# A state-space scan on one core: the root mean square made per token, positions added by TensorE, one input spread moved, separators left out of two products

**Profile.** How to read it: one execution, slowest core, us unless ns; L and a number is a source line. 1 busy time by engine, 2 the same in 40 slices (tenths; PEclk the granted TensorE clock), 3 DMA queues, 4 the chain that set the end, 5 groups by cost and what they waited for, 6 DMA issues and landing times.

```text
span 618.1 us, 8609 instructions
## 1 busy us (share of the span) xinstructions
PE 494.9 (80%) x2595; PEld 343.8 (56%) x2595; DVE 500.9 (81%) x937; ACT 292.2 (47%) x536; POOL 182.4 (30%) x193
## 2 busy tenths in 40 slices
PE   7777877777888867786466366969999999999995
PEld 5533333333434423342122033669999999999994
DVE  2457999999999999999989848487777777787783
ACT  1557476565764657646762132423334343343341
POOL 0022453434434344343555641101111111110100
PEclk9887789998789899889567555979999999999998
DMA  6144380823708246093462130000000000000000
GB/s 200 52 119 132 96 215 14 223 75 101 208 12 226 71 97 153 13 211 124 105 147 97 37 103 0 1 1 7 6 13 6 6 13 6 6 13 6 12 8 13
DMA packets 17448, 45.56 MB, mean 74 GB/s; under 512 B 2801, under 2 KB 6993, under 8 KB 17431
## 3 DMA queue, kind: packets, MB, share of 16 engines
q1 hardware_dynamic: 16503, 45.03, 27.5%
q10 hardware_dynamic: 928, 0.33, 0.2%
HBM read 41.76 MB, written 3.59 MB: 73 GB/s over the span
## 4 chain that ended last, share of the span: by engine, by line
PE 49%; DVE 19%; issue 15%; ACT 6%; DMA 5%; POOL 3%; SPq 1%; DVEq 1%; POOLq 0%; ACTq 0%
PE psum L549 22%; PE psum L577 6%; DVE ch L992 6%; DVE h L982 4%; DVE v L964 3%; PE psum L328 3%; DMA abar<-lnd_rows 3%; PE psum L360 2%; PE psum L560 2%; PE psum L400 2%; ACT L609 2%; DMA raw_rest<-in_w_rest_dram 1%; ACT ze L609 1%; DMA patch_sb<-in_patches_dram 1%; PE psum L521 1%
## 5 line engine op out<-in xcount | busy, mean ns | idle before, releaser
L794 POOL TENSOR_TENSOR vsum<-v 128x888 f32<-128x888 f32 x63 | 105.0, 1667 | 184.2 <-DVE h L982 159.6
L982 DVE TENSOR_TENSOR_SCAN h<-abar,vsum 128x888 f32<-128x888 f32 x64 | 135.5, 2117 | 3.7
L609 ACT ACTIVATE abar<-abar,decay_bias 128x288 f32<-128x288 f32 x186 | 85.6, 526 | 64.8 <-DMA abar<-lnd_rows 64.8
L360 PE MATMUL psum<-u,spread 32*128 32x296 f32 x384 | 54.9, 504 | 52.3 <-DVE v L964 49.1
L964 DVE TENSOR_TENSOR v<-psum,b_rows 128x888 f32<-128x888 f32 x64 | 67.9, 1060 | 8.8 <-PE psum L360 8.8
L609 ACT ACTIVATE h<-psum 128x576 f32<-128x576 f32 x54 | 35.2, 651 | 77.7 <-PE psum L549 77.7
L360 PEld LDWEIGHTS psum<-u,spread 32*128 32x128 f32 x384 | 21.6, 201 | 85.9 <-DVE v L964 75.6
L400 PE MATMUL psum<-ch,gather 128*32 128x296 f32 x384 | 51.5, 482 | 21.2 <-DVE ch L992 21.2
L992 DVE TENSOR_TENSOR ch<-h,psum 128x888 f32<-128x888 f32 x64 | 68.3, 1068 | 0.1
L328 PE MATMUL psum<-patch_sb,w_tok_sb 128*128 128x296 f32 x192 | 64.8, 472 | 0.7 <-DMA patch_sb<-in_patches_dram 0.7
L1185 DVE TENSOR_TENSOR prod<-psum,h 128x576 f32<-128x576 f32 x54 | 40.9, 758 | 20.0 <-ACT h L609 20.0
(11 more groups left out here) (199 smaller groups left out, 851.1 us busy)
## 6 DMA issues: line engine op xcount, KB each, us to landing
abar<-lnd_rows SPq DMA_DIRECT2D x62, 444.0 KB, 8.2
patch_sb<-in_patches_dram SPq DMA_DIRECT2D x7, 888.0 KB, 10.9
lnd_rows<-lnd SPq DMA_DIRECT2D x48, 37.0 KB
raw_low<-in_w_low_dram SPq DMA_DIRECT2D x3, 576.0 KB
raw_tail<-in_w_tail_dram SPq DMA_DIRECT2D x3, 576.0 KB
out_dram<-ot SPq DMA_DIRECT2D x18, 96.0 KB, 1.6
raw_rest<-in_w_rest_dram SPq DMA_DIRECT2D x3, 297.0 KB
patch_sb<-in_patches_dram SPq DMA_DIRECT2D x2, 444.0 KB, 5.6
```

Source lines behind the costliest of these rows:

```text
L360: mm = nc.tensor.matmul(bank(i, 128, W), spread[rows, q, :], u[rows, par, k * W:(k + 1) * W], start=True, stop=True, tile_position=(r * 32 ...
L609: i = nc.scalar.activation(out, in_, f, **kw)
L794: nc.gpsimd.tensor_tensor(vsum[:, m % 2], v[:, m % 2, 0:3 * W], v[:, m % 2, 1:3 * W + 1], ALU.add).then_inc(s_vs, 1)
L982: V.tensor_tensor_scan(f3(h[:, :, :]), f3(abar[:, m % AB]), vsum[:, m % 2], 0.0, ALU.mult, ALU.add).then_inc(s_h, 1)
```

**Starting point.**

| | before |
|---|---|
| median of 3 runs | 620.33 us (619.48 to 621.53) |
| the profiled execution: its time, its span | 619.89 us, 618.1 us |
| PE busy | 494.9 us (80%) |
| DVE busy | 500.9 us (81%) |
| ACT busy | 292.2 us (47%) |
| POOL busy | 182.4 us (30%) |
| mean granted clock of TensorE | 0.886 |

**Task.**

```python
out = einsum('bnd,de->bne', patches, W) + b + pos_emb            # embedding
B_sel, C_sel = (x @ W_bc)[..., :n], (x @ W_bc)[..., n:]
delta = softplus(x @ W_dt @ W_dtp + b_dt)
delta = delta * rsqrt(mean(delta * delta, axis=-1) + 1e-06) * rms_scale
delta = soft_clamp(delta, 0.0001, 10.0)                          # center + half_range * tanh(...)
half = 0.5 * delta[..., None] * A
A_bar = (1.0 + half) / (1.0 - half)
B_bar = sqrt(delta[..., None]) * B_sel[:, :, None, :] / (1.0 - half)
x_in = 0.5 * (x + x_prev)
# h[t] = A_bar[t] * h[t-1] + B_bar[t] * x_in[t]
y = sum(C_sel[:, :, None, :] * h, axis=-1) + D_param * x
```

**Change tried.** Squares are summed by PE with the squares as stationary operand, so that a token's mean square lies on a partition (3 columns instead of 296). ACT scales it and adds the epsilon, POOL takes the power of -0.5, ACT puts the result on the diagonals of three identities, and PE spreads them over all rows with a product by ones; one DVE product applies it. The channel's scale moves into the following tanh. The refinement of the root by DVE falls away. The positions become the last product of each embedding sum on PE, and ACT copies the result, where DVE added them. The spread of u for step 3 of the next octet stands ahead of the last `add_states` of an octet and no longer behind the next octet's C product. v, ch, and the two PE products that read or feed them leave the separator columns out, and the pieces of the embedding and the next octet's softplus sum stand in other steps.

```diff
+                    nc.tensor.matmul(bank(7 - half, 128, W), w_tok_sb[:, c, half * 128:half * 128 + 128],
+                                     patch_sb[:, par, c, :], start=(c == 0), stop=False)
                     if c == KC - 1:
-                        mm.then_inc(s_emb, 1)
+                        if not after and half == 0:
+                            pe.wait_ge(s_id, 16)
+                            pe.wait_ge(s_setup, 1)
+                        nc.tensor.matmul(images(bank(7 - half, 128, W)), id_sb[:, :],
+                                         pos_sb[:, half, :].unsqueeze(1).to_broadcast([128, OCT, SLOT]), start=False,
+                                         stop=True).then_inc(s_emb, 1)
...
-                    nc.tensor.matmul(bank(6, 128, W), ones_sb[:, :], ze[:, 0, :], start=True, stop=False)
-                    nc.tensor.matmul(bank(6, 128, W), half_ones[:, :], ze[:, 1, :], start=False,
-                                     stop=True).then_inc(s_ms, 1)
+                    for i in range(MS):
+                        nc.tensor.matmul(bank(6, 128, 1, i), ze_all[:, i * 128:(i + 1) * 128], ones_sb[:, 0:1],
+                                         start=True, stop=False)
+                        mm = nc.tensor.matmul(bank(6, 128, 1, i), ze_all[:, W + i * 128:W + (i + 1) * 128],
+                                              half_ones[:, 0:1], start=False, stop=True)
+                    mm.then_inc(s_ms, 1)
+                if part == 5:
+                    pe.wait_ge(s_diag, x + 1)
+                    for i in range(MS):
+                        n = min(128, W - i * 128)
+                        mm = nc.tensor.matmul(bank(6, 128, n, RS_AT + i * 128), ones_sb[:, :], rs_diag[:, i, 0:n],
+                                              start=True, stop=True)
+                    mm.then_inc(s_rsb, 1)
...
-                    mm = nc.tensor.matmul(bank(i, 128, W), spread[rows, q, :], u[rows, par, k * W:(k + 1) * W],
+                    mm = nc.tensor.matmul(images(bank(i, 128, W))[:, :, 1:], spread[rows, q, :],
+                                          images(u[rows, par, k * W:(k + 1) * W])[:, :, 1:],
...
-                    mm = nc.tensor.matmul(psum[r * 32:r * 32 + 32, b, 0:W], gather[:, q, :], ch[:, m % 2, i, :],
+                    mm = nc.tensor.matmul(images(psum[r * 32:r * 32 + 32, b, 0:W])[:, :, 1:], gather[:, q, :],
+                                          images(ch[:, m % 2, i, :])[:, :, 1:],
...
-                    if m + AHEAD < STEPS or next_states:
+                    if m and (m + AHEAD < STEPS or next_states):
...
+                    pe.wait_ge(s_v, (o + 1) * STEPS + AHEAD)
+                    spread_u(1 - par, AHEAD)
...
-            PROJECT_A, PROJECT_B = {1: 2, 2: 3}, {}
-            EMBED_A, EMBED_B = {4: (3, 5), 5: (7, 9), 6: (10, 12)}, {3: (0, 3), 4: (5, 7), 5: (9, 10)}
+            PROJECT_A, PROJECT_B = {1: 2, 2: 3}, {3: 5}
+            EMBED_A, EMBED_B = {4: (4, 5), 5: (6, 8), 6: (10, 12)}, {2: (0, 2), 3: (2, 4), 4: (5, 6), 5: (8, 10)}
...
+            def tokens(x, par, k):
+                act.wait_ge(s_emb, x * 2 + k + 1)
+                fn(xt[:, par, k, :], psum[:, 7 - k, 0:W], ACT.Copy, s_xt)
...
+                    fn(idle[0:1, 14:15], clamp_bias[0:1, 0:1], ACT.Tanh)
                     act.wait_ge(s_ms, x + 1)
-
-                    fn(rt[:, :], psum[:, 6, 0:W], ACT.Ln, s_msact, scale=1.0 / D, bias=ms_eps[:, 0:1])
-                    act.wait_ge(s_msact, x * 2 + 1)
-                    fn(rs[:, :], rt[:, :], ACT.Exp, s_msact, scale=-0.5)
+                    fn(ms[:, :], psum[:, 6, 0:MS], ACT.Identity, s_msact, scale=1.0 / D, bias=ms_eps[:, 0:1])
+                if part == 3:
+                    if behind:
+                        act.wait_ge(s_rsb, x)
+                    act.wait_ge(s_rs, x + 1)
+                    for i in range(MS):
+                        n = min(128, W - i * 128)
+                        d = fn(rs_diag[:, i, 0:n], id_sb[:, 0:n], ACT.Identity, scale=rs[:, i:i + 1])
+                    d.then_inc(s_diag, 1)
                 if part == 4:
 
-                    act.wait_ge(s_rms, x * 5 + 5)
-                    fn(zr[:, :, :], dl[:, :, :], ACT.Tanh, s_tanh, scale=1.0 / HALF, bias=clamp_bias[:, 0:1])
-                    act.wait_ge(s_tanh, x + 1)
+                    act.wait_ge(s_rms, x + 1)
+                    for k in range(2):
+                        fn(zr[:, k, :], dl[:, k, :], ACT.Tanh, s_tanh, scale=rms_scale[:, k:k + 1],
+                           bias=clamp_bias[:, 0:1])
+                    act.wait_ge(s_tanh, x * 2 + 2)
...
+            TOKENS_AT = {5: 0, 6: 1}
...
+            def root(x):
+                pool.wait_ge(s_msact, x + 1)
+                nc.gpsimd.tensor_tensor(rs[:, :], ms[:, :], minus_half[:, 0:1].to_broadcast([128, MS]),
+                                        ALU.pow).then_inc(s_rs, 1)
...
+                    if next_states and m == 2:
+                        root(o + 1)
...
-                    dve.wait_ge(s_msact, x * 2 + 2)
-                    V.scalar_tensor_tensor(out=rt[:, :], in0=rs[:, :], scalar=-0.5 / D, in1=rs[:, :],
-                                           op0=ALU.mult, op1=ALU.mult).then_inc(s_rms, 1)
-                    dve.wait_ge(s_rms, x * 5 + 1)
-                    V.scalar_tensor_tensor(out=rt[:, :], in0=psum[:, 6, 0:W], scalar=1e-6 * D, in1=rt[:, :],
-                                           op0=ALU.add, op1=ALU.mult).then_inc(s_rms, 1)
-                if part == 4:
-                    dve.wait_ge(s_rms, x * 5 + 2)
-                    V.scalar_tensor_tensor(out=rs[:, :], in0=rt[:, :], scalar=1.5, in1=rs[:, :],
-                                           op0=ALU.add, op1=ALU.mult).then_inc(s_rms, 1)
-                    dve.wait_ge(s_rms, x * 5 + 3)
-                    for k in range(2):
-                        V.scalar_tensor_tensor(out=dl[:, k, :], in0=dl[:, k, :],
-                                               scalar=vec[:, V_RMS + k:V_RMS + k + 1], in1=rs[:, :],
-                                               op0=ALU.mult, op1=ALU.mult).then_inc(s_rms, 1)
-            def w3(ap):
-                return ap.rearrange("p (i w) -> p i w", w=W)
+                    dve.wait_ge(s_rsb, x + 1)
+                    V.tensor_tensor(dl[:, :, :], dl[:, :, :], psum[:, 6, RS_AT:RS_AT + W].unsqueeze(1).to_broadcast([128, 2, W]),
+                                    ALU.mult).then_inc(s_rms, 1)
...
-                V.tensor_tensor(w3(v[:, m % 2, 0:3 * W]), psum[:, 0:3, 0:W],
-                                b_rows[:, par, 0:W].unsqueeze(1).to_broadcast([128, 3, W]), ALU.mult).then_inc(s_v, 1)
+                V.tensor_tensor(tokens_of(v[:, m % 2, 0:3 * W]),
+                                psum[:, 0:3, 0:W].rearrange("p i (n s) -> p i n s", s=SLOT)[:, :, :, 1:],
+                                images(b_rows[:, par, 0:W])[:, :, 1:].unsqueeze(1)
+                                .to_broadcast([128, 3, OCT, PATCHES]), ALU.mult).then_inc(s_v, 1)
...
+                    if next_states and m == 3:
+                        states(o + 1, 1 - par, 6)
...
-                    V.tensor_tensor(ch[:, m % 2], h[:, :, :], psum[:, 3, 0:W].unsqueeze(1).to_broadcast([128, 3, W]),
-                                    ALU.mult).then_inc(s_ch, 1)
+                    V.tensor_tensor(tokens_of(f3(ch[:, m % 2])), tokens_of(f3(h[:, :, :])),
+                                    images(psum[:, 3, 0:W])[:, :, 1:].unsqueeze(1)
+                                    .to_broadcast([128, 3, OCT, PATCHES]), ALU.mult).then_inc(s_ch, 1)
...
-            STATES_AT = {1: (1,), 2: (6, 4)}
```

More of the change, by code:

```diff
@@ L48 @@
 PIECES = 2 * GRP
+MS = -(-W // 128)
+RS_AT = 8
 V_ALOW, V_AHIGH, V_BDT, V_RMS, V_D, V_TB, V_BIAS, V_TAIL, V_N = 0, 16, 24, 26, 28, 30, 32, 33, 34
@@ L103, in vit_tower @@
         clamp_bias = sb("clamp_bias", [128, 1])
+        rms_scale = sb("rms_scale", [128, 2])
         idle = sb("idle", [1, 16])
@@ L122, in vit_tower @@
         zr = scan_sb("zr", [128, 2, W])
-        ze = scan_sb("ze", [128, 2, W])
+        ze_all = scan_sb("ze", [128, W + MS * 128])
+        ze = ze_all[:, 0:2 * W].rearrange("p (k w) -> p k w", w=W)
         dl = scan_sb("dl", [128, 2, W])
-        rt = scan_sb("rt", [128, W])
-        rs = scan_sb("rs", [128, W])
+        ms = scan_sb("ms", [128, MS])
+        rs = scan_sb("rs", [128, MS])
+        rs_diag = scan_sb("rs_diag", [128, MS, 128])
         lnd = scan_sb("lnd", [128, 2, 2, W])
@@ L201, in vit_tower @@
         s_w0, s_w3 = sem("token_first_in"), sem("token_weights_in")
+        s_id = sem("identity_in")
         s_w1, s_w2, s_patch = sem("weights1_in"), sem("weights2_in"), [sem("patch_in0"), sem("patch_in1")]
@@ L222, in vit_tower @@
         s_ms, s_msact, s_rms = sem("meansq_product"), sem("meansq_act"), sem("rms_vec")
+        s_rs, s_diag, s_rsb = sem("rms_power"), sem("rms_diagonal"), sem("rms_over_rows")
```

(98 more changed lines are left out.)

**Predicted.** DVE was taken to pace the scan stage (36.9 of 38.5 us per octet). Root 14.4, u's spread about 5, position sums 2.4 and columns 3.7 us, together about 25, less 2, gave 597 us, 592 to 607 in 8 of 10 cases.

**Effect.** The kernel now needs 1.2% more time.

The changed kernel took 628.45 us (625.8 to 630.14, 4 runs) against 620.71 us: a ratio of 1.0123, 95% interval 1.0082 to 1.0163. It is slower, though DVE is busy for 11 us less.

A forecast was written before the change was run, and what follows sets the result against it.

The forecast's parts named there:

- the refinement's 2.76 us: Scan stage, between ch and the next scan: without the root's refinement the gap shrinks from 3.96 to 1.20 us per octet.
- one product of about 0.71 us per octet: The product replacing the refinement covers 592 columns, estimated from 1.06 us for 888; net gain 2.05 us per octet.
- 2 us in all taken back: Deduction for the root's path over five engine changes, PE's added products and spread, and less time for rows by DMA.
- the first octet about cancels: In the first octet the shorter refinement and the extra hand-offs were to about cancel.
- The other terms, about 11 us: Scan stage: earlier spread of u about 5 us, twelve position sums off DVE 2.4 us, 24 columns left out 3.7 us.
- 0.029 forecast: Leaving out 24 of 888 columns saves 0.029 us in each of 128 products of about 1.06 us, 3.7 us.
- The strongest way to the other side: Late diagonals stall DVE in step 3 and PE's later spreads; four-dimensional v and ch run 0.2 us slower each; near 624 us.
- The net gain of 14.4 us: Scan stage: refinement gone, one product instead, net 2.05 us in each of the seven octets that prepare a following one.

**Why the prediction was wrong.**

Forecast were 597 us, 23 us less than before; measured were 628.45 against 620.71 us. The main cause is the new root mean square, and within it the place of its pieces in the in-order queues: with the old root put back and all else of the change kept the kernel took 610.4 us, so the new root costs 18 us; with the new root kept and only its spread moved ahead of the correction products on PE it took 616.1 us.

- That the refinement's 2.76 us between step 2 and step 3 of each octet fall away was right: the distance of those two scans went from 6.85 to 4.04 us.
- That one product of about 0.71 us per octet comes instead, with 2 us in all taken back for the new path and PE's added work, was the step that failed: the wait for that product was put at next to nothing. The product took 0.77 us, but the next distance, step 3 to 4, went from 4.09 to 7.38 us. DVE waited 12.3 us in seven octets for the spread of the root, which PE started 2.1 to 4.4 us behind the ready diagonals, since three other groups of products stood ahead of it. Moved ahead of two of them, the wait fell to 1.4 us. The wait went along with the granted clock: between the diagonals and the spread it was 1.00 in three of the seven octets, where step 3 to 4 took 5.78 to 6.96 us, and 0.66 to 0.72 in the other four, where it took 6.89 to 8.93 us. No run changed the clock alone. The scan of step 3 also met a POOL sum held up by POOL's root and took 2.5 to 3.3 us in place of 2.0 in six of the seven octets; with the spread moved it still did.
- That the root's later end costs nothing behind step 3 was taken for granted, and wrong. The clamp, the square root and u follow it, u began 3.31 us behind the scan of step 4 where it had been 0.99, and POOL had u ahead of the neighbour sum of step 6. DVE waited 1.49 us per octet for that sum, 10.5 us in all, and step 5 to 6 went from 4.91 to 6.20 us. With u behind that sum on POOL the kernel took 621.1 us, 7.4 us less, but of the time per octet that this run gained only 0.67 us lay in the steps 5 to 7; 1.14 us lay in step 3 to 4, where nothing was moved and PE's granted clock was higher (1.00 between the diagonals and the spread in six of the seven octets).
- That the first octet about cancels was wrong: the first scan starts at 47.7 and no longer at 42.2 us, and at 42.2 with the old root put back. About 1.1 us of this lies ahead of the root. On PE the spread stood behind the products that embed the first half of octet 1 and started 4.07 us behind the diagonals (33.70 against 29.63 us). Moved ahead of most of them it left the start at 47.1 us, since ACT's queue then held the tanh behind a copy that waited for those same products.
- The other terms, about 11 us, came out near that: 9.8 us together with the old root put back. The wait for u's spread went from 6.3 to 0.5 us in the changed kernel, and v and ch lost about 0.02 us each (1059 to 1037 ns for v, against 0.029 forecast); four-dimensional operands did not slow them.
- The strongest way to the other side that was named, late diagonals, a wait of DVE in step 3 and slower v and ch, 624 us, was near in time, and half right in mechanism: the wait in step 3 came, but the diagonals were in time and the queue behind them was not.
- PE's added work for the positions was not the cause: with the positions taken off PE the kernel stayed at 630.3 us (625.6 to 631.8).
- The net gain of 14.4 us that the new root was to bring was seen in no run. With the arithmetic of the change kept and three pieces moved (the spread on PE, u on POOL, the spread in the first octet), the scan stage took 298.2 us, against 314.4 with the change and 299.3 with the old root, and the kernel 612.4 us against 610.4 with the old root. What holds the rest back is open in part; the scans, which POOL's operations hold up, took 143.8 us in all there, as with the change, 140.4 with the old root put back and 135.5 before.

How the cost of the new root divides, by the profiled executions, whose spans differ by 19.6 us (628.0 and 608.4 us): 314.4 less 299.3 is 15.1 us in the scan stage, 47.7 less 42.2 is 5.5 us before it, and 1.0 us comes back behind the scans. In the scan stage, over the seven octets that prepare a following one, step 2 to 3 is 17.4 us shorter than with the old root put back, step 3 to 4 is 22.4 us longer and step 5 to 6 is 10.4 us longer, 15.4 us together.

**What to carry to other kernels.**

A chain that is moved off the busiest engine isn't off its path: what counts is when its last hand-off comes back, so go through each in-order queue that it crosses and count what stands in front of it at that moment. A piece that comes back half a step later also makes its followers later, and a queue that holds a far-off need in front of a near one (u ahead of the next sum) turns that into a second wait. Price a replacement at the place where it is waited for, not only by its own duration.

**What the runs showed of the hardware that was not expected.**

- A scan that starts while POOL runs an operation on two tensors stands still until that ends. In three places of the changed kernel the scan ended 1.86 us after POOL's instruction, and in the traces of all kernels here the scans that met POOL so ended 1.85 to 1.92 us after it: POOL 220.98 + 1.67 = 222.65, scan 222.01 + 2.50 = 224.51; POOL 232.69 + 1.45 = 234.14, scan 233.43 + 2.57 = 236.00; and the third 142.07 + 1.67 = 143.74, scan 142.29 + 3.31 = 145.60. The third in the timeline:

```profile
142.07 1.67 POOL L841 TENSOR_TENSOR vsum<-v 128x888 f32<-128x888 f32 x1
...
142.29 3.31 DVE L1024 TENSOR_TENSOR_SCAN h<-abar,vsum 128x888 f32<-128x888 f32 x1
```

  The Trainium skill (SBUF — State Buffer, section on the two separate sides) calls the port pair that DVE and GpSimd share an exclusive lock, held for the whole instruction, also for a DVE operation with two SBUF inputs when it meets a GpSimd operation that reads SBUF; the trace agrees. Steps that became shorter brought such meetings too: step 1 to 2 went from 5.24 to 5.74 us even with the old root.

- Three columns cost PE no less than 296. At a granted clock of 1.00 the six small products of the mean square took 1.47 us from the start of the first to the end of the last, the two wide products before 1.26 us; at a granted clock of 0.50 the six took 2.72 us in the first octet. PE before, then after (each row is two records, and the rows overlap):

```profile
210.47 0.77 PE L351 MATMUL psum<-ze,ones_sb 128*128 128x296 f32 x2
211.07 0.66 PE L352 MATMUL psum<-ze,half_ones 128*128 128x296 f32 x2
```

```profile
218.20 0.35 PE L364 MATMUL psum<-ones_sb,ze 128*128 128x1 f32 x2 [1.37 <-ACT ze L637]
...
219.31 0.36 PE L366 MATMUL psum<-half_ones,ze 128*128 128x1 f32 x2
```

- The same order of products took longer where the granted clock was low. From the start of the diagonals to DVE's product, in two octets of the changed kernel (us; PE, PEld, DVE, ACT and POOL busy; clock; DMA):

```profile
142.19:148.39 6.20, 6.20 (x27) 3.03 (x27) 3.31 (x2) 2.19 (x6) 3.21 (x2) 0.72 0.00 0
183.00:186.86 3.86, 3.86 (x25) 1.85 (x24) 3.28 (x3) 2.19 (x6) 1.92 (x2) 1.00 0.00 0
```

  At 1.00 that stretch took 3.86 us and DVE waited 0.45 us of it for the root, at 0.72 it took 6.20 us with a wait of 2.78 us; PE was busy throughout in both. The whole octets took 38.1 and 41.9 us. Before the change an octet took 38.5 us at 0.96 and 38.8 us at 0.87. That the clock is the cause was not tested by a run.
